# Six column panels with whole-slab tiles, a centring per block at the end, and the branch on the flag inside the fifth panel

## The chip, the cores and the metric

One Trainium2 chip, the program on 8 cores, each core with 640 of the 5120 rows of the result. The metric is the device time of the slowest core in microseconds (us). The kernel before takes 348.32 us (median of 3 runs, 347.99 to 348.35). Differences under about 0.2% (0.7 us) can't be told from no change.

## The reference, cut to what matters

```
h   = relu(layernorm(x))                     # x: 5120 x 64
e   = par0 * par1 * (diag[:, None] * h @ W) + h   # W_u, par_u for rows 0..2047, W_i, par_i for the rest
r   = adj @ (adj.T @ e)                      # adj: 5120 x 5120 float32, some 105 MB
out = (r - mean(r)) * rsqrt(var(r) + 1e-5) * gamma + beta + h
x1  = x + out
...                                          # second network: prunes edges of adj by a threshold
return x1 + second_network(relu(layernorm(x1)), adj)
```

The second network adds nothing where the greatest magnitude of `adj` is so small that no edge passes its threshold. The kernel computes a flag from that maximum and runs the second network (`both_layers`) only if it is 1. With these inputs it is 0, so only x1 is computed and stored.

## The kernel before, in words

Each core computes its own 640 rows of x1 (five blocks of 128 rows). For that it must read all of `adj` once: `adj.T @ e` needs every row. `adj` stands in memory as 8 slabs of five row blocks, the core's own slab first, each slab cut into column panels (`PANELS` = 2048, 1536, 1024, 512). For one panel after another the core streams all 40 row blocks through a ring of `SLOTS` = 5 tiles; `TILES` says how many row blocks a tile holds. A tile crosses slab borders where it must and is then loaded in several pieces (`pieces`).

Per tile the engines do this. SP waits until the slot is free (`tile_used`, raised by TensorE after its last product of the tile) and issues the loads (L1664), all on one queue. TensorE waits for the landing, turns the core's own blocks (`turn_own`, L1886, first tiles of a panel only; ScalarE copies them to `turned`, L1716) and multiplies each block with the embedding `emb` into a bank of PSUM that holds the panel's part of `adj.T @ e` (`products`, L1894, chunks of 512 columns, two halves of the partitions side by side). When a panel is complete, ScalarE copies the sum out (L1726), TensorE turns it (`turn_edge`, L1922, L1924), VectorE reads it into `edge` (L1811), and TensorE multiplies it with `turned` into the rows of `adj @ (...)` (`row_products`, L1934), two columns of 128 in each of the next panel's tiles. In the first panel TensorE and VectorE also make the embedding, in `PARTS` = 5 parts of 8 blocks (L1757 to L1778, L1868, L1875).

After the last tile nothing is left to stream, and what follows runs in sequence: the last panel's copy, turn, read and row products, a copy of the rows (L1739, L1844), a product with the centring matrix (`centre`, L1977), squares (L1742), their sum and the variance (L1848, L1849), the root (L1745), the reciprocal with a Newton step (L130, L123 to L125), five scaled additions (L1856), and the store of the result (L1677).

VectorE takes the greatest magnitude of each panel's `turned` (`greatest`, L1798) and, in the last panel, makes the flag from it (`flag`, L1816, a turn on TensorE at L1968, L1820, L1822). Only after the block of instructions has ended on all engines does every engine load the flag (`values_load`, L2038) and branch (L2041): with the flag at 0 they jump past the whole code of `both_layers` to a last block in which SP waits for the store.

```
edges_left = nc.values_load(k.flag[0:1, 0:1], min_val=0, max_val=1)
with nc.If(edges_left > 0):
    both_layers(k)
with nc.Block() as block:
    @block.sync
    def _(sp):
        sp.wait_ge(k.first_stored, 16)
```

Of the kernel before, what the change touches and what calls it, by code (L numbers as in the profile page):

```python
# [20 lines left out]
P = 128  # L21
# [15 lines left out]
PANELS = (2048, 1536, 1024, 512)  # L37
PANEL_AT = tuple(sum(PANELS[:n]) for n in range(len(PANELS)))
CHUNKS_OF = tuple(cols // BANK for cols in PANELS)


TILES = ((1, 1) + (2,) * 19, (2,) * 20, (4,) * 10, (4, 4) + (8,) * 3 + (4, 2, 2))
TILE = max(max(sizes) * cols for sizes, cols in zip(TILES, PANELS))
SLOTS = 5
PARTS = 5
PART = NB // PARTS

ROW_SHARE = (0, 2, 2, 2)
# [3 lines left out]
def units():  # L52

    return [(panel, sum(sizes[:n]), sizes[n]) for panel, sizes in enumerate(TILES) for n in range(len(sizes))]

# [11 lines left out]
def loads():  # L67

    counts, out = [0] * SLOTS, []
    for u, (_, first, n) in enumerate(UNITS):  # L70
# [9 lines left out]
PART_AT = {u: max(0, first + PER) // PART for u, (panel, first, n) in enumerate(UNITS)  # L80
           if panel == 0 and (first == 0 or first % PART == PER and first + PER < NB)}
# [27 lines left out]
class Chain:  # L109


    def __init__(self, eng, sem):
        self.eng, self.sem, self.n = eng, sem, 0
# [1453 lines left out]
class OwnRows:  # L1567


    def __init__(self, k):  # L1570
# [6 lines left out]

        self.turned = [m.new(f"own_turned{r}", [P, max(PANELS[r::2]) // P, OWN]) for r in range(2)]
        emb_at = m.take(4 * NB * D)
        self.emb = m.at("own_emb", emb_at, [P, NB, D])  # L1580

        self.h2_t = m.at("own_h2_t", emb_at, [P, OWN])
# [5 lines left out]
        h_t_at = [m.take(4 * BANK) for j in range(2)]  # L1588
        self.h_t = [m.at(f"own_h_t{j}", h_t_at[j], [D, BANK]) for j in range(2)]

        self.wide = [m.at(f"own_wide{j}", h_t_at[j], [P, BANK]) for j in range(2)]
        self.rest = m.new("own_rest", [P, OB, D])

        self.edge = [m.at(f"own_edge{r}", x_at + r * 4 * PANELS[0] // P * D, [P, max(PANELS[r::2]) // P, D]) for r in range(2)]
        self.ident = m.new("own_ident", [P, P])
        self.fold, self.centre = m.new("own_fold", [P, D]), m.new("own_centre", [P, D])

# [6 lines left out]
        self.greatest, self.top = m.new("own_greatest", [P, len(PANELS)]), m.new("own_top", [P, 1])  # L1604
# [3 lines left out]
def own_rows(k):  # L1608
# [15 lines left out]
    h2_out, h2_back, h2_var, h2_root = k.sem("own_h2_out"), k.sem("own_h2_back"), k.sem("own_h2_var"), k.sem("own_h2_root")  # L1624
    h2_squared = k.sem("own_h2_squared")
# [16 lines left out]
    def edges_before(panel):  # L1642

        return sum(len(banks) for banks in PANEL_BANKS[:panel])

    def groups_before(panel):

        return OB * (PANEL_AT[panel] // BANK)
# [456 lines left out]
```

## Time and profile before

| what | value |
|---|---|
| median of 3 runs | 348.32 us |
| the profiled execution, its own time | 350.18 us |
| its span on the slowest core (core 2) | 348.3 us; 1.9 us lie outside it |
| spans of the 8 cores | 342.5 to 348.3 us |
| TensorE busy | 267.8 us (77%) |
| VectorE, ScalarE busy | 68.0 us, 39.6 us |
| moved by the DMA engines | 106.75 MB, 306 GB/s over the span |

The page divides the span into 40 slices and gives each engine's busy share in them, and the rate of the DMA engines; the chain of waits follows the work that ended last backwards to what released it. TensorE is "PE" in the rows, its weight loads "PEld", VectorE "DVE", ScalarE "ACT", SyncE "SP" (its instruction queue "SPq"). A product of float32 operands stands in the trace as two records. The two records of one half run beside those of the other half.

### The profile page before, as it was taken

The numbers are of one execution on the slowest core, as the hardware profiler recorded it, in microseconds if no ns is written. First come the engines' busy times: TensorE is split into PE (matmuls) and PEld (weight loads), VectorE is DVE, ScalarE is ACT, GpSimd is POOL, SyncE is SP. The second block draws the span as 40 slices with busy tenths as digits, with TensorE's granted clock in tenths as the row PEclk, the third lists the DMA queues.
The fourth block names the chain that finished last, engine by engine and source line by source line (L and its number), as shares of the span: only waits on it lengthen the run. The fifth ranks groups of instructions, "written<-read, shape, count | busy, mean of one in ns | idle before, by whom it ended". The sixth has DMA issues, their size and how long they took to land.

```text
span 348.3 us, 3035 instructions; the slowest of 8 cores (342.5 to 348.3 us)
## 1 busy us (share of the span) xinstructions
PE 267.8 (77%) x1323; PEld 112.7 (32%) x1323; DVE 68.0 (20%) x102; ACT 39.6 (11%) x75; POOL 1.7 (0%) x11
## 2 busy tenths in 40 slices
PE   0777899877967975779999667575999968798870
PEld 0634534224215321434333112113443322333230
DVE  4388801001000930011700000000051000040013
ACT  1325301001001000523000000002410000300010
POOL 1000000000000000000000000000000000000000
PEclk9999999988895899999999998987899998999896
DMA  7999999999999999999999999999999999999300
GB/s 180 319 337 339 335 332 313 339 331 317 338 337 330 330 325 334 322 340 329 325 308 339 331 335 325 334 344 327 341 334 333 331 340 326 331 338 334 129 0 27
DMA packets 12548, 106.75 MB, mean 306 GB/s; under 512 B 1392, under 2 KB 1648, under 8 KB 5104
## 3 DMA queue, kind: packets, MB, share of 16 engines
q1 hardware_dynamic: 12528, 106.49, 92.3%
q8 instruction: 12, 0.20, 0.2%
q14 instruction: 8, 0.07, 0.1%
HBM read 106.32 MB, written 0.16 MB: 306 GB/s over the span
## 4 chain that ended last, share of the span: by engine, by line
DMA 52%; PE 37%; DVE 5%; ACT 3%; issue 1%; SPq 1%; DVEq 0%; ACTq 0%
DMA own_ring<-slab 52%; PE ps L1894 23%; PE ps L1886 6%; PE ps L1934 4%; PE ps L1875 2%; ACT own_turned L1716 2%; DVE own_edge L1811 1%; ACT own_h_t L1705 1%; PE ps L1924 1%; PE ps L1868 1%; PE ps L1922 1%; DVE own_squares L1760 0%; DVE own_centred L1759 0%; DVE own_var L1761 0%; PE ps L1977 0%
## 5 line engine op out<-in xcount | busy, mean ns | idle before, releaser
L1894 PE MATMUL ps<-own_ring,own_emb 128*64 128x512 f32 x800 | 193.5, 629 | 37.5 <-DMA own_ring<-slab 35.8
L1894 PEld LDWEIGHTS ps<-own_ring,own_emb 128*64 128x64 f32 x800 | 56.8, 143 | 157.2 <-issue 96.1
L1886 PE MATMUL ps<-own_ident,own_ring 128*128 128x128 f32 x200 | 31.9, 310 | 20.4 <-DMA own_ring<-slab 15.7
L1886 PEld LDWEIGHTS ps<-own_ident,own_ring 128*128 128x128 f32 x200 | 24.4, 156 | 32.3 <-issue 14.8
L1811 DVE COPY own_edge<-ps 128x512 f32<-128x512 f32 (+1 forms) x6 | 3.6, 602 | 152.3 <-PE ps L1922 149.8
L1716 ACT ACTIVATE own_turned<-ps 128x512 f32<-128x512 f32 x50 | 27.9, 595 | 39.7 <-PE ps L1886 39.3
L1798 DVE TENSOR_REDUCE own_greatest<-own_turned 128x1 f32<-128x10240 f32 (+3 forms) x4 | 27.3, 6817 | 17.2 <-ACT own_turned L1716 17.2
L1934 PE MATMUL ps<-own_turned,own_edge 128*64 128x320 f32 x160 | 25.0, 435 | 2.7 <-DVE own_edge L1811 2.7
L1726 ACT ACTIVATE own_wide<-ps 128x512 f32<-128x512 f32 x6 | 3.4, 596 | 172.8 <-PE ps L1894 172.8
L1776 DVE TENSOR_TENSOR own_h<-ps,own_small 128x512 f32<-128x512 f32 x5 | 3.5, 691 | 71.6 <-PE ps L1875 71.5
L1934 PEld LDWEIGHTS ps<-own_turned,own_edge 128*64 128x64 f32 x160 | 11.1, 137 | 17.3 <-issue 8.6
L1875 PE MATMUL ps<-own_small,own_h_t 64*128 64x64 f32 x80 | 11.7, 304 | 3.7 <-ACT own_h_t L1705 3.7
L1705 ACT ACTIVATE own_h_t<-ps 64x512 f32<-64x512 f32 x10 | 5.4, 584 | 65.1 <-PE ps L1868 65.1
L1875 PEld LDWEIGHTS ps<-own_small,own_h_t 64*128 64x128 f32 x80 | 10.9, 216 | 5.2 <-ACT own_h_t L1705 5.2
L1868 PE MATMUL ps<-own_ident,own_emb 128*64 128x128 f32 x40 | 6.1, 304 | 4.0 <-DMA own_ring<-slab 4.0
L1868 PEld LDWEIGHTS ps<-own_ident,own_emb 128*64 128x64 f32 x40 | 4.6, 123 | 6.9 <-DMA own_ring<-slab 5.8
L1757 DVE TENSOR_REDUCE own_mean<-own_x 128x8 f32<-128x512 f32 x5 | 3.4, 684 | 4.5 <-DMA own_x<-x_turned 4.4
L1820 DVE TENSOR_REDUCE own_top_one<-ps 1x1 f32<-1x128 f32 x1 | 0.3, 279 | 19.6 <-PE ps L1968 19.6
L1760 DVE TENSOR_TENSOR own_squares<-own_centred 128x512 f32<-128x512 f32 x5 | 3.5, 692 | 0.2
L1759 DVE TENSOR_TENSOR own_centred<-own_x,own_mean 128x512 f32<-128x512 f32 x5 | 3.5, 692 | 0.2
L1767 DVE TENSOR_TENSOR own_centred<-own_centred,own_root 128x512 f32<-128x512 f32 x5 | 3.5, 692 | 0.2
L1778 DVE TENSOR_TENSOR own_emb<-own_emb,own_h 128x512 f32<-128x512 f32 x5 | 3.5, 691 | 0.2
(43 smaller groups left out, 32.9 us busy)
## 6 DMA issues: line engine op xcount, KB each, us to landing
own_ring<-slab SPq DMA_DIRECT2D x19, 2048.0 KB, 22.6
own_ring<-slab SPq DMA_DIRECT2D x20, 1536.0 KB, 19.5
own_ring<-slab SPq DMA_DIRECT2D x17, 1024.0 KB, 20.5
own_ring<-slab SPq DMA_DIRECT2D x10, 768.0 KB, 17.1
own_ring<-slab SPq DMA_DIRECT2D x8, 512.0 KB, 18.1
own_ring<-slab SPq DMA_DIRECT2D x2, 1280.0 KB, 15.8
own_x<-x_turned SPq DMA_DIRECT2D x5, 256.0 KB, 12.9
own_ring<-slab SPq DMA_DIRECT2D x4, 256.0 KB, 17.8
```

Of the source, the lines that this page charges most:

```text
L1705: nc.scalar.activation(o.h_t[j][:], k.bank(HT_BANKS[j], rows=slice(0, D)), ACT.Copy).then_inc(ht_copied, 1)
L1716: nc.scalar.activation(o.turned[panel % 2][:, q * PER:(q + 1) * PER, b * P:(b + 1) * P], k.bank(TURN_BANKS[n % 2]).rearrange("p (m c) -> p ...
L1759: link(nc.vector.tensor_tensor(o.centred[:], x, mean.unsqueeze(2).to_broadcast(shape), ALU.subtract))
L1760: link(nc.vector.tensor_tensor(o.squares[:], o.centred[:], o.centred[:], ALU.mult))
L1767: link(nc.vector.tensor_tensor(o.centred[:], o.centred[:], rstd.unsqueeze(2).to_broadcast(shape), ALU.mult))
L1798: nc.vector.tensor_reduce(o.greatest[:, panel:panel + 1], rows, AX.X, ALU.max, apply_absolute_value=True)\
L1811: nc.vector.tensor_copy(by_chunk, turned).then_inc(edge_read, 1)
L1868: done = nc.tensor.transpose(k.bank(HT_BANKS[j], P, m * P, slice(0, D)), o.emb[:, part * PART + j * PER + m, :], o.ident[:])
L1875: done = nc.tensor.matmul(k.bank(HW_BANK, D, n * D), o.h_t[n // PER][:, n % PER * P:(n % PER + 1) * P], o.w[0 if users else 1], start=True ...
L1886: done = nc.tensor.transpose(k.bank(TURN_BANKS[n % 2], P, m * P), tile(u)[:, at, c:c + P], o.ident[:])
L1894: return nc.tensor.matmul(k.bank(PANEL_BANKS[panel][q // 2], rows=slice(D * half, D * half + D)), o.emb[:, b, :], tile(u)[:, at, q * BANK: ...
L1934: done = nc.tensor.matmul(k.bank(bank, ROW_COLS, rows=slice(D * h, D * h + D)), o.edge[panel % 2][:, j + h, :], o.turned[panel % 2][:, j + ...
```

## The change

`PANELS` becomes (1024, 1024, 1024, 1024, 768, 256), worked in chunks of 512, 384 (fifth panel) and 256 columns (sixth). A tile is now one whole slab, five row blocks, in one load, except for the first two tiles (2 and 3 blocks) and the last two (3 and 2 blocks); the ring has still five slots, each now as large as the largest tile (five blocks of 1024 columns). The embedding is made in 8 parts of 5 blocks; its product is issued one tile ahead of its use. Each panel's `row_products` are put at named tiles (`ROWS_AT`).

The sixth panel's own blocks are loaded right after the fifth's, so that the greatest magnitude of both is taken in one reduction (`greatest(BESIDE)`) and the flag can be made while the fifth panel streams. The stream ends its first part after the tile (4, 15), the fourth of the fifth panel (`EARLY`); SP has by then issued five tiles more. All engines then load the flag and branch, and the rest of the stream (`end`) stands in both parts of the branch: ahead of `both_layers` in one, alone in the other.

At the end, centring is folded into the turn of the panel's sum (`centre2`, `centre`); the rows of the first five panels are copied out during the sixth panel (`COPY_ROWS_AT`) and put back by block into five banks with a product with `fold` (`fold_rows`); the sixth panel's row products are added by block to these banks, and ScalarE squares and sums each block as it comes. The waits on the x parts, the copies and the sums are the same in kind.

```diff
-PANELS = (2048, 1536, 1024, 512)
+PANELS = (1024, 1024, 1024, 1024, 768, 256)
...
-TILES = ((1, 1) + (2,) * 19, (2,) * 20, (4,) * 10, (4, 4) + (8,) * 3 + (4, 2, 2))
+CHUNK = (512, 512, 512, 512, 384, 256)
+BESIDE = len(PANELS) - 2
 SLOTS = 5
-PARTS = 5
+TILE = OB * max(PANELS)
+PARTS = CORES
...
 def units():
+    out = [(0, 0, 2), (0, 2, 3)] + [(0, first, OB) for first in range(OB, NB, OB)]
+    for panel in range(1, BESIDE):
+        out += [(panel, first, OB) for first in range(0, NB, OB)]
+
+    out += [(BESIDE, 0, OB), (BESIDE + 1, 0, OB)]
+    for panel in (BESIDE, BESIDE + 1):
+        out += [(panel, first, OB) for first in range(OB, NB - OB, OB)]
+        out += [(panel, NB - OB, OB)] if panel == BESIDE else [(panel, NB - OB, 3), (panel, NB - 2, 2)]
+    return out
...
+EARLY = UNITS.index((BESIDE, 3 * OB, OB)) + 1
+EDGE_AT = [(panel, OB) for panel in range(1, len(PANELS))]
+ROWS_AT = {(panel, (2 + j) * OB): (2 * j, 2) for panel in range(1, len(PANELS)) for j in range(PANELS[panel - 1] // P // 2)}
+COPY_ROWS_AT, FOLD_AT = (len(PANELS) - 1, 5 * OB), (len(PANELS) - 1, 6 * OB)
...
+    def sync_stream(sp):
+        for u in range(min(EARLY + SLOTS, len(UNITS))):
...
+            load_tile(sp, u)
+
+    def sync_end(sp):
+        for u in range(EARLY + SLOTS, len(UNITS)):
+            load_tile(sp, u)
+
+        sp.wait_ge(x1_ready, OB)
+        sp.dma_start(k.out_v, o.rest[:]).then_inc(k.first_stored, 16)
...
+    def scalar_end(act):
+        scalar_units(act, range(EARLY, len(UNITS)))
+        for b in range(OB):
+
+            act.wait_ge(h2_done, b + 1)
+            nc.scalar.activation(o.squares[:, b, :], k.bank(H2_BANKS[b], D), ACT.Square, accum_out=o.h2_ssq[:, b:b + 1])\
+              .then_inc(h2_squared, 1)
+        act.wait_ge(h2_squared, OB)
+        nc.scalar.activation(o.h2_sd[:], o.h2_ssq[:], ACT.Sqrt, bias=o.eps[:], scale=1.0 / D).then_inc(h2_root, 1)
...
+    def vector_end(dve):
...
+        for b in range(OB):
+
+            dve.wait_ge(h2_squared, b + 1)
+            if b == OB - 1:
+                link(nc.vector.tensor_scalar(tmp, ssq[:], 1.0 / D, LN_EPS, ALU.mult, ALU.add))
+                link(nc.vector.reciprocal(inv[:], tmp))
+            link(nc.vector.tensor_tensor(o.centred[:, b, :], k.bank(H2_BANKS[b], D), o.gamma, ALU.mult))
+
+        dve.wait_ge(h2_root, 1)
+        link(nc.vector.tensor_tensor(inv[:], sd[:], inv[:], ALU.mult))
+        link(nc.vector.scalar_tensor_tensor(tmp, inv[:], -0.5, sd[:], ALU.mult, ALU.mult))
+        link(nc.vector.scalar_tensor_tensor(inv[:], tmp, 1.5, inv[:], ALU.add, ALU.mult))
...
+    def tensor_end(pe):
+        tensor_units(pe, range(EARLY, len(UNITS)))
+        turn_edge(pe, LAST)
+
+        pe.wait_ge(edge_read, len(PANELS))
+        for b in range(OB):
+            for m in range(PANELS[LAST] // P):
+                done = nc.tensor.matmul(k.bank(H2_BANKS[b], D), o.turned[LAST][:, m, b * P:(b + 1) * P],
+                                        o.edge[LAST % 2][:, m, :], start=False, stop=True, skip_group_check=True)
+            done.then_inc(h2_done, 1)
...
     k = Kernel(nc, ins, out)
-    own_rows(k)
+    end = own_rows(k)
 
     edges_left = nc.values_load(k.flag[0:1, 0:1], min_val=0, max_val=1)
     with nc.If(edges_left > 0):
+        end()
         both_layers(k)
-    with nc.Block() as block:
-        @block.sync
-        def _(sp):
-
-            sp.wait_ge(k.first_stored, 16)
-
+    with nc.Else():
+        end()
```

TensorE around the flag, before (the last tiles, L1968 the turn of the maximum, L1924 to L1977 the end, L2038 the load of the flag):

```order
258 L1894 MATMUL ps<-own_ring_155,own_emb 64x512 [waits own_tile_loaded3]
259 L1894 MATMUL ps<-own_ring_155,own_emb 64x512
260 L1968 MATMUL ps<-own_ident,own_top 1x128 [waits own_top_ready]
261 L1924 MATMUL ps<-own_fold,own_wide_168 128x64 [waits own_edge_read,own_edge_out]
262 L1924 MATMUL ps<-own_fold,own_wide_168 128x64 x3
263 L1934 MATMUL ps<-own_turned_158,own_edge_171 64x320 [waits own_copied,own_edge_read]
264 L1934 MATMUL ps<-own_turned_158,own_edge_171 64x320 x7
265 L1977 MATMUL ps<-own_centre,own_h_t 128x64 [waits own_h2_out]
266 L1977 MATMUL ps<-own_centre,own_h_t 128x64 x4
267 L1657 UNCONDITIONAL_BRANCH
268 L2038 TENSOR_LOAD flag [waits barrier_Pool_Activation_PE_DVE_SP_release]
269 L2042 COMPARE_AND_BRANCH
```

And now, at the tile (4, 15):

```order
251 L1922 MATMUL ps<-own_ring_154,own_emb 64x384 [waits own_tile_loaded2]
252 L1922 MATMUL ps<-own_ring_154,own_emb 64x384 x9
253 L1947 MATMUL ps<-own_turned_158,own_edge_171 64x320 [waits own_copied,own_edge_read]
254 L1947 MATMUL ps<-own_turned_158,own_edge_171 64x320 x3
255 L1990 MATMUL ps<-own_ident,own_top 1x128 [waits own_top_ready]
256 L2005 UNCONDITIONAL_BRANCH
257 L2109 TENSOR_LOAD flag [waits barrier_Pool_Activation_PE_DVE_SP_release]
258 L2113 COMPARE_AND_BRANCH
```

The turn of the maximum, the load of the flag and the branch have moved ahead of the last tiles.

SP now, from the last loads ahead of the branch to the loads behind it (a load's width is per partition: 3840 is five blocks of 768 columns):

```order
50 L1674 DMA own_ring_152<-slab 128x3840 [waits own_tile_used]
51 L1674 DMA own_ring_153<-slab 128x3840 [waits own_tile_used]
52 L1674 DMA own_ring_154<-slab 128x1280 [waits own_tile_used]
53 L2005 UNCONDITIONAL_BRANCH
54 L2109 TENSOR_LOAD flag [waits barrier_Pool_Activation_PE_DVE_SP_release]
...
633 L2028 UNCONDITIONAL_BRANCH
634 L1674 DMA own_ring_155<-slab 128x1280 [waits own_tile_used]
635 L1674 DMA own_ring_156<-slab 128x1280 [waits own_tile_used]
```

The last seven loads stand behind the branch; rows 55 to 632 are the other part of it.

TensorE now, the last two tiles and what follows them in the part that runs:

```order
9753 L1922 MATMUL ps<-own_ring_155,own_emb 64x256 [waits own_tile_loaded3]
9754 L1922 MATMUL ps<-own_ring_155,own_emb 64x256 x2
9755 L1922 MATMUL ps<-own_ring_156,own_emb 64x256 [waits own_tile_loaded4]
9756 L1922 MATMUL ps<-own_ring_156,own_emb 64x256
9757 L1936 MATMUL ps<-own_centre,own_wide_168 128x64 [waits own_edge_read,own_edge_out]
9758 L1936 MATMUL ps<-own_centre,own_wide_168 128x64
9759 L1999 MATMUL ps<-own_edge_171,own_turned_157 128x64 [waits own_edge_read]
9760 L1999 MATMUL ps<-own_edge_171,own_turned_157 128x64 x9
```

The turn has two products instead of four, and ten products of 64 columns stand where eight of 320 and five of 64 columns stood.

## Rows read from the trace of the kernel before

**Rows 1.** Spans and mean granted clock of three of the eight cores

```profile
core 0: 342.5 us, clock 0.924
...
core 2: 348.3 us, clock 0.936
...
core 5: 346.9 us, clock 0.927
```

**Rows 2.** The page: rate in 40 slices, DMA queues, packets

```profile
GB/s 180 319 337 339 335 332 313 339 331 317 338 337 330 330 325 334 322 340 329 325 308 339 331 335 325 334 344 327 341 334 333 331 340 326 331 338 334 129 0 27
DMA packets 12548, 106.75 MB, mean 306 GB/s; under 512 B 1392, under 2 KB 1648, under 8 KB 5104
...
q1 hardware_dynamic: 12528, 106.49, 92.3%
```

**Rows 3.** Stretches of core 2: engines' busy us (records), clock, DMA share, GB/s

```profile
200.00:240.00 40.00, 25.56 (x96) 6.76 (x96) 0.00 (x0) 1.09 (x2) 0.00 (x0) 0.90 1.00 335
...
320.00:324.00 4.00, 1.90 (x14) 0.77 (x12) 0.00 (x0) 0.00 (x0) 0.00 (x0) 1.00 0.98 342
324.00:328.00 4.00, 4.00 (x14) 1.12 (x10) 0.00 (x0) 0.00 (x0) 0.00 (x0) 0.57 0.32 128
328.00:332.00 4.00, 4.00 (x20) 1.15 (x16) 0.00 (x0) 0.00 (x0) 0.00 (x0) 1.00 0.00 0
```

**Rows 4.** The chain that ended last, its last part: start, us, what

```profile
323.36 8.81 PE ps L1894 x32
332.19 0.61 ACT own_wide L1726
...
332.85 1.12 PE ps L1924 x8
...
334.52 2.40 PE ps L1934 x16
...
341.89 0.59 DVE own_rest L1856 x3
```

**Rows 5.** Timeline, SP: the store of the result

```profile
342.50 0.35 SPq L1677 DMA_DIRECT2D own_out<-own_rest  x1
```

**Rows 6.** DMA queues and issues in 344.2 to 347.9 us; issues of the whole span

```profile
q14 instruction: 4, 0.03, 3.3%
q8 instruction: 1, 0.02, 1.7%
...
own_out<-own_rest SPq DMA_DIRECT2D x1, 160.0 KB, 1.8
```

**Rows 7.** Timeline, the flag on TensorE and VectorE

```profile
332.08 0.27 PE L1968 MATMUL ps<-own_ident,own_top 128*1 128x128 f32 x1
332.38 0.28 DVE L1820 TENSOR_REDUCE own_top_one<-ps 1x1 f32<-1x128 f32 x1 [19.62 <-PE ps L1968]
332.70 0.14 DVE L1822 TENSOR_SCALAR flag<-own_top_one 1x1 int32<-1x1 f32 x1
```

**Rows 8.** Groups of instructions by form: records, busy us, mean ns, idle before

```profile
L1977 PE MATMUL ps<-own_centre,own_h_t 128*128 128x64 f32 x10 | 1.3, 280 | 0.6 <-DVE own_h_t L1844 0.6
...
L1739 ACT ACTIVATE own_h_t<-ps 128x320 f32<-128x320 f32 x1 | 0.4, 437 | 4.2 <-PE ps L1934 4.2
...
L1811 DVE COPY own_edge<-ps 128x256 f32<-128x256 f32 x1 | 0.4, 425 | 1.2 <-PE ps L1924 1.2
...
L130 DVE RECIPROCAL own_root<-own_root 128x5 f32<-128x5 f32 x1 | 0.2, 191 | 0.0
...
L1856 DVE SCALAR_TENSOR_TENSOR own_rest<-own_centred,own_root,own_rest 128x64 f32<-128x64 f32 x5 | 1.1, 280 | 0.0
...
L1798 DVE TENSOR_REDUCE own_greatest<-own_turned 128x1 f32<-128x5120 f32 x1 | 5.5, 5487 | 3.1 <-ACT own_turned L1716 3.1
```

**Rows 9.** Timeline, TensorE: a landed tile and its row products; a half-clock tile; a wait

```profile
264.44 1.25 PE L1934 MATMUL ps<-own_turned,own_edge 128*64 128x320 f32 x8
265.51 3.60 PE L1894 MATMUL ps<-own_ring,own_emb 128*64 128x512 f32 x16
...
285.58 5.35 PE L1894 MATMUL ps<-own_ring,own_emb 128*64 128x512 f32 x16 [2.94 <-DMA own_ring<-slab]
...
219.71 2.80 PE L1894 MATMUL ps<-own_ring,own_emb 128*64 128x512 f32 x12 [1.70 <-DMA own_ring<-slab]
```

**Rows 10.** DMA queues in 219.6 to 220 us

```profile
q8 instruction: 1, 0.02, 15.2%
```

More of the change, by code:

```diff
@@ new lines, in load_tile @@
+    def load_tile(sp, u):
+        panel, first, n = UNITS[u]
+        if u >= SLOTS:
+            sp.wait_ge(tile_used, u - SLOTS + 1)
+        for slab, b, at, size in pieces(first, n):
+            sp.dma_start(tile(u)[:, at:at + size, :], o.slab_v[slab][panel][:, b:b + size, :])\
+              .then_inc(loaded[u % SLOTS], 16)
+    def sync_stream(sp):
+        for u in range(min(EARLY + SLOTS, len(UNITS))):
+            if u < PARTS:
+                sp.dma_start(o.x[:, blocks(u), :], o.x_v[:, blocks(u), :]).then_inc(x_loaded[u], 16)
+            if u == 0:
+                sp.dma_start(o.small[:], i["small"]).then_inc(weights, 16)
+            load_tile(sp, u)
@@ new lines, in turn_own, with products @@
+    def turn_own(pe, u):
+        for n, b, at, q in own_groups(u):
+            at_least(pe, own_copied, n - 1)
+            for m in range(CHUNK[UNITS[u][0]] // P):
+                c = q * CHUNK[UNITS[u][0]] + m * P
+                done = nc.tensor.transpose(k.bank(TURN_BANKS[n % 2], P, m * P), tile(u)[:, at, c:c + P], o.ident[:])
+            done.then_inc(own_turned, 1)
+    def products(pe, u):
+        panel, first, n = UNITS[u]
+        cols, chunks = CHUNK[panel], CHUNKS_OF[panel]
+        for at in range(n):
+            b = first + at
+            if panel == 0 and b % PART == 0:
+                pe.wait_ge(e_ready, b // PART + 1)
+            for q in range(chunks):
+                half = q if chunks == 2 else b % 2
+                done = nc.tensor.matmul(k.bank(PANEL_BANK[panel], cols, rows=slice(D * half, D * half + D)),
+                                        o.emb[:, b, :], tile(u)[:, at, q * cols:(q + 1) * cols],
+                                        start=b == (0 if chunks == 2 else half), stop=True, skip_group_check=True)
+        done.then_inc(tile_used, 1)
@@ new lines, in row_products @@
+    def row_products(pe, panel, first, count):
+        pe.wait_ge(edge_read, panel + 1)
+        pe.wait_ge(own_copied, groups_before(panel + 1))
+        for j in range(first, first + count, 2):
+            for n, bank in enumerate(ROW_BANKS):
+                for h in range(2):
+                    done = nc.tensor.matmul(k.bank(bank, ROW_COLS, rows=slice(D * h, D * h + D)),
+                                            o.edge[panel % 2][:, j + h, :],
+                                            o.turned[panel][:, j + h, n * ROW_COLS:(n + 1) * ROW_COLS],
+                                            start=panel == 0 and j == 0, stop=True, skip_group_check=True)
+        if first + count == PANELS[panel] // P:
+            done.then_inc(rows_done, 1)
@@ L1981, in select_own @@
+    return end
 def select_own(k):
```

510 lines of the change are left out of this document (238 added, 272 removed).

## The prediction

> **What bounds the kernel now.** First the spans of the cores [rows 1]: 342.5 to 348.3 us, so what is said of core 2 holds for all within some us. Then the rate in slices [rows 2]: from the second slice to the 37th it stands between 308 and 344 GB/s. The loads bound the kernel: 106.75 MB must come, and the main queue's packets took 92.3% of the span, 321.5 us of each of 16 engines. TensorE waits for tiles, not they for it (in the stretch from 200 us it is busy 25.56 of 40 us while the DMA share is 1.00 [rows 3]). The end is different. The stretches at the end [rows 3] show the DMA share fall from 0.98 to 0.32 and to 0.00 by 328 us; the span ends at 348.3. So some 20 us come after the loads, and in them the chain of waits [rows 4] and the timeline [rows 5] show three pieces: TensorE's products of the last tiles until 332.2 (323.36 + 8.81), 4.1 us behind the loads; a chain of small steps until the store is issued at 342.50, 10.3 us; and 5.8 us from there to the end, of which the store itself needs 1.8 [rows 6]. In the rest, five packets of code come in over the instruction queues [rows 6]: the flag is loaded and the engines jump past a large piece of code.
>
> The profiled execution took 350.18 us, its span is 348.3, and the median of the runs is 348.32. The sum below is in the profiled span; the median is taken to lie where the span does, 1.86 below the execution's own time.
>
> **The loads.** The bytes stay. The packets grow: 80 loads of tiles become 50 in SP's order, and fewer are short. The rate hardly hangs on this (335 GB/s with 12 KB pieces, 342 near the end with short ones [rows 3]); against it stand eight x loads of 1280 bytes per partition instead of five of 2048. I take 1.0 us off (bounds 0 and 2): the last loads land at 327.1. The deeper ring changes nothing where the share is 1.00 already.
>
> **Panels, tiles and embedding.** The panels' sums are turned in six pieces as before, with products by `centre2` in place of turns, and the embedding comes in smaller parts, all on TensorE, VectorE and ScalarE beside loads; a slab of 1024 columns takes 2.62 MB / 332 GB/s = 7.9 us to come and ten chunks of TensorE at 0.45 us (3.60 us for eight [rows 9]), 4.5 us, plus 1.1 of row products. Nothing, while the queue is full. Cover gone, the turning of own blocks would cost most: it is only at a panel's start, with five slots behind it.
>
> **The branch inside the stream.** TensorE stops after tile (4, 15). Ahead of the jump: the turn of the maximum, its reduction and the flag, 332.08 to 332.84 = 0.8 us [rows 7]; the maximum itself (5120 elements, 5.5 us [rows 8]) is over before, as own blocks of both panels come three tiles earlier. Then barrier, load of the flag, jump and code: at most the 342.85 to 348.3 of the present end, 5.5, less some 0.3 of the last barrier. That makes 6.0 us with idle queues. Here the code must come through engines that are full of loads. The lower bound of that extra is 0. The one view of it in mid-stream: a code packet started in 219.6 to 220 us [rows 10], when TensorE had been without work for 1.6 us (it was idle for 1.70 until 219.71 [rows 9]), so it may have been under way that long. I take 1.5 us more, 7.5 in all; the upper bound is the queue ahead, four tiles.
>
> The five code packets right behind the present jump [rows 6] show that the jump fetches its target. The Trainium skill ("Runtime: NRT & Kernel Launch", Instruction fetch mechanics) has the rule that prefetch is sequential, so that a taken branch out of the window stalls for a fetch: it speaks against a branch inside the stream, and the rows agree. Without a fetch the stop would be under the 5.9 us of the next paragraph and the sum 1.6 less.
>
> What is queued behind the stop: SP has five tiles out by then, so loads go on. A tile of 768 columns is 1.97 MB, 5.9 us. Tile (4, 15) is worked in 3.2 (ten chunks of 384: 3.60 x 10/8 x 384/512 = 3.4, 3.2 without the pipeline's end) and 1.1 of row products, so the stop begins 4.3 after its landing, and (4, 35) lands 4 x 5.9 - 4.3 = 19.4 after the stop's begin. Until then TensorE has (4, 20), (4, 25), (4, 30) to do: 4.3 + 4.3 + 3.2 = 11.8. After an idle time the granted clock has fallen to its lower level, 1.2 GHz, for some us (a mean of 0.57 in 324 to 328 us, after a wait [rows 3]); a tile that followed a wait of 2.94 took 5.35 instead of 3.60 [rows 9], so I add 1.7. The stop may last 19.4 - 13.5 = 5.9 us for free; 7.5 costs 1.6.
>
> **The last panel.** From the landing of (4, 35) 35 blocks of 131 KB are left, 4.6 MB, 13.8 us. TensorE has: (4, 35) 3.2; the products of 35 blocks at 0.21, 7.5; the turn of the fifth panel's sum, six records, 0.7; three pairs of row products at 1.08 (eight records of 320 columns [rows 9]), 3.2; five products with `fold`, 1.1 (ten records of 64 columns took 1.3 with their first latency [rows 8]). 15.7 us, 1.9 more than the loads. With the 1.6 above TensorE ends 3.5 behind the loads, at 330.6. Now it is 4.1 behind, so the smaller last tiles give back little: the work on the fifth panel has moved there. SP's last loads wait on tiles (5, 10) and (5, 15), each some 3 us ahead of need.
>
> **The chain of small steps**, now 10.3 us from the last product. After it: the copy out, 256 columns, 0.4 (320 take 0.437 [rows 8], 512 took 0.61 [rows 4]); the turn, four records instead of eight (1.12 [rows 4]), 0.6; the read of 128 columns, 0.3 (256 take 0.425 [rows 8]); twenty records of 64 columns, 20 x 0.11 + 0.3 = 2.5, where now eight products of 320 take 2.40 [rows 4], two copies of rows 0.5 and five products 1.3; the last block's square 0.25; VectorE's scale, reciprocal and product with gamma 0.7 beside the root (0.19 the reciprocal [rows 8]); three small steps 0.6; five additions 1.1 [rows 8]; seven hand-overs at 0.05 to 0.08, 0.5. Together 7.0, that is 3.3 less. The four earlier squares and products with gamma run beside TensorE.
>
> **The end** after the store is issued: 1.8 for the store [rows 6] and some 0.6 for the barrier and the closing jumps, 2.4 instead of 5.8. Bounds: 2.2, and 5.8 if the jump out of the branch's other part fetched code as well; it goes to the next instruction, so I take the low one.
>
> **Sum.** 327.1 + 3.5 + 7.0 + 2.4 = 340.0 us.
>
> **The rivals.** *TensorE keeps up* (0.17): the stop is under 5.9 and the last panel's small pieces overlap better, so it ends 0.6 behind the last loads: 337.1. For it speaks that the clock need not fall and that the last landings are spread out (share 0.32 over the last 4 us [rows 3]); against it the 15.7 us of work.
>
> *The fetch waits for one queued load* (0.13). Each engine has eight pieces of each tile; if a code packet waits until a tile's pieces ahead of it are moved, the stop is 5.9 longer than 6.0, 11.9, and TensorE is 6.0 + 1.9 behind: 344.4. "DMA: Bandwidth & Descriptors" of the Trainium skill (Queues, rings and completion order) says that an engine drains a whole packet of some 9 to 17 descriptors before it goes to another queue, which speaks for this. For it also: rows 9 and 10 give only a lower bound. Against: in mid-stream no wait of TensorE stands out for code.
>
> *The fetch waits for the queue* (0.07): code comes behind all that is queued, up to four tiles, 23.6 us. Then the loads behind the branch are not issued before the queue is dry, and TensorE stands before four landed tiles. Each us of stop beyond 5.9 moves the end by one: 340.0 holds 7.5, so from a stop of 16 us on the kernel is slower than before (over 349.0), and 29.6 us would give 362. The place is the code fetch behind L2113; nothing in the trace excludes it, since all fetches in mid-stream are made ahead.
>
> *It does nothing* (0.02): terms that miss cancel the gain, with a stop of 15 us or a second stop of 3 to 4 us at the end where the engines leave the branch: 347.6 to 349.0. The remaining 0.61 is the forecast, in which TensorE's clock in the last tiles is the largest open term: one tile at the lower level costs 1.7, two 3.4.
>
> **How the numbers follow.** The forecast's own range is 338 to 343.5 (loads 1, stop 1.5, clock 3.4, steps 0.5). *Keeps up* (337.1) belongs into the range, with 1 us for the loads; of *one queued load* (344.4) the most. I give 336.5 to 345.5; beyond it lie the queue rival, no effect and the wings, 0.2. Faster by over 0.2%, what a measurement can tell from no change: 0.61 + 0.17 + 0.13 = 0.91; within 0.2%: 0.02; slower: 0.07.
>
> **What would show it.** The DMA share stays near 1.00 from 20 us to the last 4, also around the branch; a gap there means the stop was over 16 us. TensorE's gap after tile (4, 15) should be 6 to 9 us, and TensorE continuously busy from it to the last tile. The last product should come 2 to 5 us after the last loads, the store 7 after it, the end 2.4 after that. The prediction is wrong if TensorE is waiting for the last tile, if the stop is over 10 us, or if code packets and a pause follow the store.

## The result, and the profile after

The changed kernel takes **355.64 us** (median of 10 runs, 352.97 to 357.88); the kernel before, beside it on the same chip, 348.23 (346.83 to 350.29). The ratio is **1.020** with a 95% interval of 1.016 to 1.024: slower by 2.0%, where 340.0 us was forecast, faster than before. The ten runs of the kernel before spread by 1.0%, so the 0.2% given ahead of the prediction as the smallest difference that can be told is too fine; the intervals beside the ratios hold. The profiled execution took 353.42, 2.2 below the median, where that of before lay 1.9 above its own; so the two profiles differ by less than the two medians.

The spans of three of the eight cores, which lie between 347.2 and 351.3 us [rows 1 are those of before]:

```profile
core 4: 347.2 us, clock 0.939
core 6: 350.8 us, clock 0.940
core 7: 351.3 us, clock 0.945
```

The page of core 7, granted clock, DMA share and rate in 40 slices of 8.8 us [rows 2]:

```profile
PEclk9999999989999899899999899999989999559997
DMA  7999999999999999999999999999999999944630
GB/s 172 329 343 333 313 338 334 338 346 331 335 329 345 336 331 340 329 335 324 338 328 338 338 338 345 336 331 338 340 328 332 339 336 325 333 147 147 194 109 19
```

Up to slice 35 the rate is that of before. Then it halves, with 44 us still to go, and the clock is at its lower level for two slices. The stretches show who stopped (busy time of PE, PEld, DVE, ACT, POOL, then clock, DMA share, GB/s) [rows 3]:

```profile
290.00:300.00 10.00, 3.98 (x27) 1.62 (x23) 1.73 (x4) 0.00 (x0) 0.00 (x0) 0.94 0.98 325
300.00:310.00 10.00, 1.54 (x2) 0.29 (x3) 0.00 (x0) 0.00 (x0) 0.00 (x0) 0.50 0.99 318
310.00:320.00 10.00, 9.38 (x44) 5.31 (x45) 0.00 (x0) 0.00 (x0) 0.00 (x0) 0.71 0.31 107
320.00:330.00 10.00, 10.00 (x65) 5.92 (x62) 0.00 (x0) 0.49 (x1) 0.00 (x0) 1.00 0.44 144
330.00:340.00 10.00, 10.00 (x85) 8.04 (x83) 1.05 (x2) 0.44 (x1) 0.00 (x0) 1.00 0.65 196
```

From 300 to 310 TensorE does two records while the loads run at 0.99. From 310.62 on it is TensorE that is never idle and the loads that are: the five tiles issued ahead of the branch are in, and SP's next loads wait for `tile_used`. The bound has changed sides, from loads to TensorE. Its timeline around the branch:

```profile
292.54 1.25 PE L1947 MATMUL ps<-own_turned,own_edge 128*64 128x320 f32 x8
293.71 0.27 PE L1990 MATMUL ps<-own_ident,own_top 128*1 128x128 f32 x1
302.94 1.54 PE L1922 MATMUL ps<-own_ring,own_emb 128*64 128x384 f32 x2 [8.96 <-issue]
310.62 5.64 PE L1922 MATMUL ps<-own_ring,own_emb 128*64 128x384 f32 x17 [6.13 <-issue]
```

The stop has **two pauses**: 8.96 us from the turn of the maximum, two product records, then 6.13 more; 16.6 us from 293.98 to 310.62. On all eight cores the pauses are 8.7 to 9.8 and 4.7 to 6.1. "issue" says that TensorE waited for nothing that the profile shows. What it lacked was code, as the packets of 294 to 312.5 us suggest (queue, packets, MB, share):

```profile
q1 hardware_dynamic: 504, 5.55, 89.9%
q14 instruction: 8, 0.07, 1.3%
q8 instruction: 3, 0.05, 1.0%
```

The times of the three larger packets (q8, 16 KB) fit the two pauses. The first starts at 300.43, ahead of the first record at 302.94; the second at 308.19, ahead of the record at 310.62; the third at 312.08. That q8 carries TensorE's code is read from this fit; the packets name no engine.

The end of core 7 [rows 4, 5]:

```profile
340.74 1.51 PE L1922 MATMUL ps<-own_ring,own_emb 128*64 128x256 f32 x10
342.72 0.66 PE L1936 MATMUL ps<-own_centre,own_wide 128*128 128x64 f32 x4 [0.47 <-ACT own_wide L1729]
343.76 2.44 PE L1999 MATMUL ps<-own_edge,own_turned 128*128 128x64 f32 x20 [0.38 <-DVE own_edge L1779]
349.05 0.35 SPq L1690 DMA_DIRECT2D own_out<-own_rest  x1
```

The last product ends at 342.25, the store is issued 6.8 us later, and the span ends 2.2 us after that (7.0 and 2.4 were forecast).

I use four pieces from here on, each a mean over the eight cores of a profiled execution, worked out from its trace: when the last packet of the loads ends, how far the last product of a tile ends behind it, from there to the store's issue, from there to the end of the span. The last column is the median over all runs of what an execution took beyond the span of its slowest core. The times of kernels are compared only where they were measured on one chip, since the chips differ: the kernel before took 343.39 us (median) beside e1 to e4, 348.14 beside a0 to e7, 342.57 beside e8 to e11.

```
kernel                      last load  product behind  to store  to end   span   outside
before                        327.3        1.9           10.35     5.9    345.4     1.8
changed                       336.0        4.7            6.9      2.2    349.8     2.1
e1 end first, then branch     321.5        4.3            6.9      7.2    339.9     3.9
e2 target moved by 8          325.8        4.6            7.2      2.2    339.8     2.2
e3 one tile ahead             332.1        4.7            6.8      2.2    345.9     1.8
e4 taken part first           321.7        4.3            6.8      6.6    339.4     3.2
a0 changed, again             336.5        4.7            7.0      2.2    350.4     2.0
e5 end as before              325.7        4.4            6.95     6.1    343.1     3.6
e6 and (4, 35) split          323.9        3.3            6.9      6.1    340.1     3.8
e7 padded, one tile earlier   331.1        4.7            7.1      2.2    345.1     2.1
e8 rows left out              320.1        2.45           7.1      6.1    335.7     1.8
e9 target moved by 1          332.6        4.9            7.1      2.2    346.8     2.1
e10 equal last panels         320.9        3.6           11.2      6.2    341.9     1.8
e11 nothing queued            338.5        4.5            6.9      2.2    352.1     1.8
```

"Target moved by 8" counts transposes; each is two records. Before, seven of the cores have the last product 1.4 to 1.7 us behind the last load; only core 2, whose page the prediction read, has 4.1.

### The profile page after: what moved, and what is told of

Its sections match the earlier page's. It is cut to its first block and busy times, and to the rows that moved or that the text cites. A ratio compares the mean times of both kernels' runs of the same rounds, so it can differ in the third digit from the quotient of the medians.

```text
span 351.3 us, 3322 instructions; the slowest of 8 cores (347.2 to 351.3 us)
## 1 busy us (share of the span) xinstructions
PE 271.5 (77%) x1425; PEld 126.6 (36%) x1425; DVE 74.2 (21%) x148; ACT 42.4 (12%) x98; POOL 2.5 (1%) x15
## 5 line engine op out<-in xcount | busy, mean ns | idle before, releaser
L1922 PE MATMUL ps<-own_ring,own_emb 128*64 128x512 f32 (+2 forms) x880 | 196.1, 586 | 49.7 <-DMA own_ring<-slab 29.1
L1922 PEld LDWEIGHTS ps<-own_ring,own_emb 128*64 128x64 f32 x880 | 67.8, 143 | 158.6 <-issue 106.5
L1721 ACT ACTIVATE own_turned<-ps 128x512 f32<-128x512 f32 (+2 forms) x55 | 28.2, 556 | 25.9 <-PE ps L1909 25.8
L1831 DVE TENSOR_REDUCE own_greatest<-own_turned 128x1 f32<-128x5120 f32 x5 | 27.4, 5476 | 0.0
L1742 ACT ACTIVATE own_h_t<-ps 64x512 f32<-64x512 f32 (+1 forms) x16 | 6.0, 424 | 23.0 <-PE ps L1890 23.0
L1809 DVE TENSOR_TENSOR own_h<-ps,own_small 128x320 f32<-128x320 f32 x8 | 3.9, 492 | 19.0 <-PE ps L1899 19.0
L1933 PEld LDWEIGHTS ps<-own_centre,own_wide 128*128 128x128 f32 x38 | 4.6, 191 | 3.4 <-issue 3.4
L1933 PE MATMUL ps<-own_centre,own_wide 128*128 128x128 f32 x38 | 5.6, 288 | 0.0
L1792 DVE TENSOR_TENSOR own_centred<-own_x,own_mean 128x320 f32<-128x320 f32 x8 | 3.9, 492 | 0.3
L1800 DVE TENSOR_TENSOR own_centred<-own_centred,own_root 128x320 f32<-128x320 f32 x8 | 3.9, 492 | 0.3
## 6 DMA issues: line engine op xcount, KB each, us to landing
own_ring<-slab SPq DMA_DIRECT2D x1, 1536.0 KB, 13.1
```

The source lines that it names most:

```text
L1721: nc.scalar.activation(o.turned[panel][:, q * m:(q + 1) * m, b * P:(b + 1) * P], k.bank(TURN_BANKS[n % 2], CHUNK[panel]).rearrange("p (m c ...
L1742: nc.scalar.activation(o.h_t[j][:], k.bank(HT_BANKS[j], rows * P, rows=slice(0, D)), ACT.Copy).then_inc(ht_copied, 1)
L1792: link(nc.vector.tensor_tensor(o.centred[:], x, mean.unsqueeze(2).to_broadcast(shape), ALU.subtract))
L1800: link(nc.vector.tensor_tensor(o.centred[:], o.centred[:], rstd.unsqueeze(2).to_broadcast(shape), ALU.mult))
L1809: link(nc.vector.tensor_tensor(o.h[:], k.bank(HW_BANK, PART * D).rearrange("p (b d) -> p b d", d=D), o.diag[:, b].unsqueeze(2).to_broadcas ...
L1831: nc.vector.tensor_reduce(o.greatest[:, panel:panel + 1], rows, AX.X, ALU.max, apply_absolute_value=True)\
```

## The experiments

**e1.** The stream and its end in one piece, the branch last.

```
-    edges_left = nc.values_load(...)
-    with nc.If(edges_left > 0):
-        end()
-        both_layers(k)
-    with nc.Else():
-        end()
+    end()
+    edges_left = nc.values_load(...)
+    with nc.If(edges_left > 0):
+        both_layers(k)
```

> The whole stream runs without a break, and the flag is loaded and the jump made after the store, as before the change; panels, tiles and the end by blocks stay as changed. If the code fetches at the jump inside the stream are the cause: TensorE's pause after tile (4, 15) falls from 16.9 us to under 2, the last loads land at 326 to 328 us instead of 337.7, the last product comes 2 us after them, the store 6.8 us after that, and the end 5.8 us after the store: a span of 341 to 342, a ratio to before of 0.98. If instead the five-block tiles, the last panel's work or the deeper ring cost the time: the span stays at 349 or more.

345.04 us, ratio 1.004 (1.002 to 1.007), where 0.98 was expected. The pause behind (4, 15) is down to 1.0 us, and TensorE still ends 4.3 us behind the loads instead of 2, so the lateness is not the stop's alone. The gain was lost again at the end: `end()` waits for the store, and only then come the flag, the jump and its code. The span ends 7.2 us after the store's issue, and an execution takes 3.9 us more than its span instead of 1.8.

**e2.** Eight unused transposes behind `both_layers`, in the branch's first part, which is not executed, so the target of the jump moves by 16 records.

```
         both_layers(k)
+        with nc.Block() as block:
+            @block.tensor
+            def _(pe):
+                for _ in range(4):
+                    nc.tensor.transpose(k.bank(0, P), k.ident[:], k.ident[:])
+                    nc.tensor.transpose(k.bank(1, P), k.ident[:], k.ident[:])
```

> Eight turns of TensorE that never run are added behind the second network in the part of the branch that is not taken, so TensorE's code behind the jump begins some 20 instructions further on. If the second pause (6.1 us after two records) is the end of a piece of code that was reached right after the jump: it disappears, the first pause of 9 us stays, the span falls by 5 to 7 us to about 345, a ratio to before of 0.99 to 1.00. If the second pause belongs to something else (the tile not landed, a wait of another engine): both pauses stay, ratio 1.02.

344.72 us, ratio 1.005 (1.003 to 1.008), where 0.99 to 1.00 was expected. Of what is executed, only the place of the jump's target differs from the change. Its core 7:

```profile
291.94 0.27 PE L1990 MATMUL ps<-own_ident,own_top 128*1 128x128 f32 x1
300.66 4.78 PE L1922 MATMUL ps<-own_ring,own_emb 128*64 128x384 f32 x20 [8.45 <-issue]
305.27 1.24 PE L1947 MATMUL ps<-own_turned,own_edge 128*64 128x320 f32 x8
```

The second pause is gone, the first is not. Where the target stands in the code decides on the second. The packets of q8 on this core agree: one starts at 298.08, in the pause, one at 304.80 while TensorE works, and the next only at 320.54.

**e3.** SP issues one tile ahead of the branch instead of five (`range(EARLY + 1)`), the rest behind it.

> SP issues one tile instead of five beyond (4, 15) ahead of the branch, the rest behind it, so the queue of loads runs dry in the pause. It will be slower as a whole. If a code fetch waits behind the core's own queued loads: TensorE's pauses fall from 9.0 and 6.1 us to some 5 and 3, as in the idle queue at the end of the kernel before (3.4 us from the jump). If the fetch is slow for another reason (the memory busy with the other cores, or the distance of the jump): both pauses stay within 1 us.

351.1 us in one run. Both pauses shrink, to 5.0 to 5.5 and 1.7 to 3.3 us on the eight cores: a fetch is slower with the core's own loads queued. With so few tiles ahead the loads stop, so nothing is gained.

**e4.** The sense of the flag is turned, so that the part that is executed stands first and no jump is taken ahead of it.

```
-            link(nc.vector.tensor_scalar(k.flag[:], o.top_one[:], NO_EDGE_BELOW, None, ALU.is_ge))
+            link(nc.vector.tensor_scalar(k.flag[:], o.top_one[:], NO_EDGE_BELOW, None, ALU.is_lt))
...
+    with nc.If(none_left > 0):
+        end()
+    with nc.Else():
+        end()
+        both_layers(k)
```

> The flag's sense is turned round, so the part that runs follows the branch directly in the code, and the jump past the second network comes at its very end, after the store has landed. If only the jump's fetch costs: TensorE's pause after (4, 15) is 2 to 3 us (flag, barrier, load of the flag), no second pause, the last loads land at 327, and the end comes 5.5 to 6.5 us after the store instead of 2.2: a span of 341 to 342.5, ratio 0.98. If a conditional branch costs the pause whatever its target: the pause stays near 9 us and the span at 345 or more.

345.07 us, ratio 1.006 (1.003 to 1.009), where 0.98 was expected. The stop is 1.8 us. A part of what is saved returns at the end, where the engines jump over the other part: 6.6 us from the store's issue to the end instead of 2.2, and 3.2 us outside the span instead of 2.1. TensorE ends 4.3 us behind the loads, as in e1.

**a0.** The change again, for the second chip.

> The changed kernel once more, so that it and the kernels of this call are timed on one chip. Expected by every theory: 1.02 times the kernel before (1.016 to 1.024 measured), two pauses of TensorE behind tile (4, 15), 8.7 to 9.8 and 4.7 to 6.1 us, the last product 4 to 6 us behind the last loads.

354.49 us, ratio 1.018 (1.014 to 1.022). The pauses are 8.4 to 9.5 and 4.5 to 5.4 us, and the last product comes 4.7 behind the loads. This repeats the first result.

**e5.** e1 with the wait for the store moved back behind the branch, as in the kernel before.

```
                 sync_end(sp)
-                sp.wait_ge(k.first_stored, 16)
...
     with nc.If(edges_left > 0):
         both_layers(k)
+    with nc.Block() as block:
+        @block.sync
+        def _(sp):
+            sp.wait_ge(k.first_stored, 16)
```

> Six panels and the stream in one piece, the flag, the jump and the wait for the store at the end in the order of the kernel before. Theory (gain of the small steps 3.4 us, TensorE's end 4 to 5 us behind the loads instead of 1.6 to 4.1, end after the store 5.8 as before): 0.993 to 0.998 of the kernel before, the last product 4 to 5 us after the last loads, small steps 6.8 to 7.0, 5.7 to 6.0 from the store's issue to the end. Rival (the six panels themselves are dearer beside the loads, e1's end was not what cost): 1.00 to 1.005, as e1. By the steps of my prediction (TensorE 1.9 behind, small steps 3.3 shorter, end 5.8): 0.985 to 0.99.

348.27 us, ratio 1.001 (0.998 to 1.004): no difference from the kernel before, in the rival's range and not in the theory's. This is the panels, the tiles and the epilogue by block without the moved branch. The small steps give 3.4 us, and 2.5 are lost at once: the last product ends 4.4 behind the loads instead of 1.9. But the spans did get shorter, which the rival does not have: that of the slowest core is 344.9 us (median of the runs) for 346.3 before, and what lies outside the span grew from 1.8 to 3.6 and took it back. Why it grew is open; e8 and e10 end with the same branch and have 1.8. Core 6, from the stop's place on:

```profile
294.77 0.27 PE L1990 MATMUL ps<-own_ident,own_top 128*1 128x128 f32 x1
296.06 3.45 PE L1922 MATMUL ps<-own_ring,own_emb 128*64 128x384 f32 x20 [1.03 <-PEq L2005]
...
306.71 3.45 PE L1922 MATMUL ps<-own_ring,own_emb 128*64 128x384 f32 x20 [1.73 <-DMA own_ring<-slab]
312.98 6.19 PE L1922 MATMUL ps<-own_ring,own_emb 128*64 128x384 f32 x30 [2.82 <-DMA own_ring<-slab]
319.10 0.94 PE L1933 MATMUL ps<-own_centre,own_wide 128*128 128x128 f32 x6
...
328.95 1.33 PE L1959 MATMUL ps<-own_fold,own_h_t 128*128 128x64 f32 x10
330.21 1.51 PE L1922 MATMUL ps<-own_ring,own_emb 128*64 128x256 f32 x10
```

Tile (4, 35) is there at 312.98; from then on TensorE never waits and needs 18.7 us to 331.72, while the loads are done at 326.98, 14.0 after it. The two waits, 1.73 and 2.82, together 4.55 us, are all the room that a longer pause may use for nothing on this core; on the eight cores the waits come to 3.1 to 4.55, 3.8 on the mean.

**e6.** e5 with tile (4, 35) loaded as three and two blocks.

```
-        out += [(panel, NB - OB, OB)] if panel == BESIDE else [(panel, NB - OB, 3), (panel, NB - 2, 2)]
+        out += [(panel, NB - OB, 3), (panel, NB - 2, 2)]
```

> e5 with tile (4, 35) loaded as three and two blocks. If the lateness of TensorE comes from the whole-slab tile that has to be worked after its landing, the products of its first three blocks (1.9 us) move ahead of the landing: the last product comes 2.0 to 3.0 us behind the last loads, 0.987 to 0.993 of the kernel before. If it comes from the work of the last panel alone, with TensorE behind before (4, 35) lands: as e5, within 0.3%.

**345.83 us, ratio 0.993 (0.990 to 0.995)**: faster than both kernels. The lateness falls from 4.4 to 3.3 us (2.0 to 3.0 was expected), which is about half of the 2.4 that the medians differ by. The loads also end 1.8 us earlier (323.9 for 325.7): 1.2 of that is time in which their queue moved nothing (5.6 us up to the last landing instead of 6.8), 0.6 the packets' own time. This is a comparison of one execution of each.

**e7.** The change with the stop behind (4, 10) (`EARLY` from `2 * OB`) and ten times two unused transposes ahead of the target.

> The change with the stop one tile earlier, behind (4, 10), and 40 unused instructions ahead of the target of the jump, so that the target stands early in its code page. Theory (one fetch of 7 us with loads queued, a stop of 8.5 to 9.5 us in one piece; one tile more of cover is 1.6 us, and the last panel's work bounds behind it): 1.6 us under what e2 took (1.005), so 0.999 to 1.003, last product 4 to 5 us behind the last loads. Rival (the stop is what makes TensorE late at the end): 0.992 to 0.997. If the place in the page is hit badly: a second pause of 4 to 6 us, 1.01 or more.

349.96 us, ratio 1.007 (1.004 to 1.009), above the expected 0.999 to 1.003; there is one pause, but the extra tile of room bought nothing. Core 3:

```profile
292.40 0.27 PE L1990 MATMUL ps<-own_ident,own_top 128*1 128x128 f32 x1 [1.91 <-DVE own_top L1837]
301.66 6.14 PE L1922 MATMUL ps<-own_ring,own_emb 128*64 128x384 f32 x20 [9.00 <-issue]
```

The maximum is now the late one (1.91 us of waiting for VectorE), so the stop grows at its front by more than the 1.6 us that the extra tile was to give. Then TensorE is busy from 301.66 to 337.77 without a wait.

**e8.** e5 without the row products of the fifth panel at (5, 10) and (5, 15): this part of the computation is left out.

```
-            if (panel, first) in ROWS_AT:
+            if (panel, first) in ROWS_AT and (panel, first) not in ((LAST, 2 * OB), (LAST, 3 * OB)):
```

> e5 with the row products of the fifth panel at tiles (5, 10) and (5, 15) left out (16 records; part of the computation is not done). If TensorE's own work behind the landing of (4, 35) sets how late it ends: 2.2 us less, the last product 2.3 to 3.0 us behind the last loads instead of 4.8, 0.993 to 0.997 of the kernel before. If TensorE only waits for the loads there: as e5, 1.001, last product 4 to 5 us behind the last loads.

340.35 us, ratio 0.994 (0.992 to 0.996). With 16 records fewer, the last product comes 2.45 us behind the loads, instead of 4.4 in e5 and 4.3 in e1, which ran on this chip: TensorE's own work in the last panel sets its end, as expected. The fall of the ratio from e5's 1.001 overstates this, as e5 has 3.6 us outside its span and e8 1.8.

**e9.** e2 with one unused transpose instead of eight.

> The change with one unused transpose ahead of the jump's target instead of e2's eight. If the second pause comes from the end of a code page a few instructions behind the target: still two pauses, 8.4 to 9.5 and 4.5 to 6 us, and fewer than the two product records that now stand between them. If e2 lost the second pause for another reason (any code between the branch's test and its target, more time): one pause.

351.2 us in one run. Core 2:

```profile
291.54 0.27 PE L1990 MATMUL ps<-own_ident,own_top 128*1 128x128 f32 x1
308.37 6.03 PE L1922 MATMUL ps<-own_ring,own_emb 128*64 128x384 f32 x20 [16.56 <-issue]
```

No record is left between the pauses; they have grown together, 14.7 to 16.6 us on the eight cores, where e2's single pause is 8.2 to 9.3. This fits the end of a code page close behind the target: two records behind it in the changed kernel, at most none here with the target moved by two, and out of sight with a target moved by 16.

**e10.** e6 with a fifth and a sixth panel of 512 columns.

```
-PANELS = (1024, 1024, 1024, 1024, 768, 256)
-CHUNK = (512, 512, 512, 512, 384, 256)
+PANELS = (1024, 1024, 1024, 1024, 512, 512)
+CHUNK = (512, 512, 512, 512, 512, 512)
```

> e6 with fifth and sixth panel of 512 columns each. Theory: a block of 512 columns is 0.79 us of loads and 0.45 us of TensorE, so TensorE catches up in the last panel and ends 1.0 to 1.8 us behind the last loads instead of 3.3; the small steps behind it grow by 3 us (copy of 512 columns, eight records of the turn, forty of row products): 9.5 to 10.3 instead of 6.8. Sum 0.5 to 1.5 us above e6: 0.994 to 0.999 of the kernel before. Rival (what e6 gained is the ring's, loads waiting for slots of small tiles): the last loads land 1 to 2 us earlier as well, and it is as fast as e6 or faster, 0.985 to 0.993.

346.49 us, ratio 1.010 (1.006 to 1.015): slower than either theory had it. TensorE catches up, as its waits show (core 0), but does not end earlier, and the end pays:

```profile
318.46 2.79 PE L1922 MATMUL ps<-own_ring,own_emb 128*64 128x512 f32 x10 [1.07 <-DMA own_ring<-slab]
321.18 1.33 PE L1959 MATMUL ps<-own_fold,own_h_t 128*128 128x64 f32 x10
322.44 2.79 PE L1922 MATMUL ps<-own_ring,own_emb 128*64 128x512 f32 x10
325.91 1.10 PE L1936 MATMUL ps<-own_centre,own_wide 128*128 128x64 f32 x8 [0.69 <-ACT own_wide L1729]
327.54 7.92 PE L1999 MATMUL ps<-own_edge,own_turned 128*128 128x64 f32 x40 [0.52 <-DVE own_edge L1779]
```

`fold` at (5, 30) now lies between two landed tiles, and the last tile comes right behind it. The forty records take 7.92 us on this core, 4.68 on core 2, and the granted clock (the third figure from the end) tells them apart, here over 327 to 336 us of core 0:

```profile
327.00:336.00 9.00, 7.94 (x41) 7.73 (x40) 1.41 (x6) 1.73 (x11) 0.00 (x0) 0.58 0.01 2
```

On core 2 it is 1.00 in 328 to 333. From the last product to the store it is 9.8 us on five cores and 13.1 to 13.8 on the three others. The slowest core sets the time.

**e11.** The change with `range(EARLY)` in place of `range(min(EARLY + SLOTS, len(UNITS)))`, so that nothing is queued at the jump.

> The change with SP's loads issued ahead of the branch only up to tile (4, 15), so that nothing is queued when the engines jump. If queued loads slow the code's fetch: TensorE's jump takes 3.3 to 3.6 us, as the one of the kernel before, instead of 7.3. If the fetch in this place is slow for another reason: 7 us again. The time is no argument, since the loads stand still for the stop: 356 to 362 us.

358.4 us in one run. The DMA share behind the stop's begin is 0.03:

```profile
293.00:300.00 7.00, 1.14 (x9) 0.33 (x5) 0.42 (x2) 0.00 (x0) 0.00 (x0) 0.87 0.03 7
```

and TensorE's branch instruction (start, duration, in the trace's raw records) takes half as long:

```
changed   core 1 294.86 7.39   core 3 294.76 7.03   core 7 295.61 7.27   (eight cores: 7.03 to 8.07)
e2        core 2 292.01 6.53   core 7 293.87 6.73                        (6.53 to 7.57)
e11       core 0 295.77 3.83   core 2 292.60 3.37   core 7 294.69 3.75   (3.37 to 3.83)
```

This is the price of the jump alone: on the mean 3.6 us when nothing is queued, and 7.5 behind the core's own loads (7.3 in e9, which ran on e11's chip).

## Why the prediction was wrong, step by step

**The branch inside the stream** is the step that failed. "I take 1.5 us more, 7.5 in all": it was 16.9 on core 7, counted as there from the start of the maximum's turn. The step has two errors. The first is the extra for loaded queues. The 6.0 for idle queues was fair (a pause of 5.0 to 5.5 in e3, 0.3 more with the turn), but the extra is 3.5 to 4.0 us instead of 1.5: jumps of 7.5 in the change and 7.3 in e9 against 3.6 in e11, pauses of 9.1 in the change and 8.7 in e2 against 5.2 in e3. I had read it from a code packet in mid-stream [rows 9, 10] whose fetch was made ahead, so the row could only give a lower bound, and I took a value beside that bound. The second error is larger and had no term at all: the target lies at the end of a code page, and the next page comes in only after the jump has landed. That is 4.7 to 6.1 us more on the eight cores. e2 and e9 show that it hangs on the place of the target, e3 (1.7 to 3.3) that it grows with the queue. The page that I drew on, the Trainium skill's "Runtime: NRT & Kernel Launch", Instruction fetch mechanics, says that an engine fetches the next block of 256 instructions while it executes the current one, and that a taken branch to a target outside its window of two blocks must wait for the target's block. Both halves agree with e2 (one pause of 8.45 us, then a packet of code that comes at 304.80 without a pause) and with e9; I used the second half alone. The rivals: *one queued load* priced the stop at 11.9, under what it was, and too high for one fetch (8.5 to 9.6 us in e2 with the turn); *the queue* had the right sign, but its mechanism is excluded, since the jump was over after 7.3 us, at 302.9, while the loads queued ahead of it ran on until 313.9 (share 0.99 from 300 to 310). Its threshold ("from a stop of 16 us on" slower than before) was too high, as e2 is slower by 0.5% with a stop of about 9. Neither had two fetches.

**What the stop may cost for nothing** was put at 5.9 us, turn and flag included. e5's waits leave 3.8 on the mean (4.55 on core 6), beside a pause of 1.0 that it has at this place anyway. a0, whose last product comes at 341.2 on the mean, is 11.2 us behind e5 (330.1) for 14 us of pauses and a clock at its lower level behind them, and e2's single pause cost 4.5 against e1 (330.4 and 325.8). "Each us of stop beyond moves the end by one" held: e9's pauses are 7.0 longer than e2's on the mean (15.6 and 8.7), and its last product comes 7.2 later (337.5 and 330.4).

**The last panel** was the second miss: "15.7 us, 1.9 more than the loads". Without the stop it is 18.7 on core 6 of e5 (17.3 to 19.0 on the eight), and TensorE ends 4.4 behind the loads on the mean. The terms: products of 256 columns at 0.245 a block instead of 0.21 (1.2 us for 35; 1.51 - 0.3 for five in the last row of e5), the turn 0.9 for 0.7, `fold` 1.25 for 1.1, and 1.7 for the lower clock on (4, 35), which follows a wait of 2.8. I had named the clock as the largest open term and left it out of this sum. e8 shows that this work sets the end. And the reading of before was off: "now it is 4.1 behind" is core 2's, where the other seven have 1.4 to 1.7. The change lost 2.5 to 2.8 us here where the prediction gave it a gain of 0.6. One page of the slowest core can't tell what is normal.

**The loads** ended at 327.1 in the forecast; without a stop, 325.7 in e5, on a chip as fast as this one. "SP's last loads wait on tiles (5, 10) and (5, 15), each some 3 us ahead of need" missed the ring: its last slots hold tiles of 2 us, so behind the stop TensorE starves the loads, and both end late.

**The chain of small steps** (7.0; 6.9 measured) and **the end** (2.4; 2.2) were right, and the jump out of the branch's other part fetched nothing.

The sum with the measured terms: 340.0, + 9.6 for the stop (11.2 for 1.6), + 2.5 for the last panel (4.4 for 1.9), - 1.4 for the loads, - 0.2 for the end: 350.5, and a0's spans have a mean of 350.4. This only says where the time lies; it does not test anything, as the 11.2 is itself the difference of a0 and e5. a0's median of 354.49 is 4.1 higher, because the slowest core is some 2 us above the mean of the eight and 2.0 lie outside the span. Of the three edits, the epilogue by block gains 3.4, the panels with their whole-slab tile lose 2.5 to 3 of it (e5), and the moved branch gains 3.9 at the end (2.2 for 6.1) and loses 11.

What stays open: how much of e6's gain is the ring's, why the clock falls on three cores alone in e10's last forty records, and why e1, e5 and e6 take 3.6 to 3.9 us outside the span.

## What to carry to other kernels

A branch costs what its code costs to fetch, and that depends on what the core's own DMA queues hold at that time and on where the target stands in its page; at the end of a kernel, with empty queues, it was about half as dear here (3.3 to 4.6 us for 6.4 to 8.1). When work of TensorE is hidden behind loads, its slack is the sum of the waits in the stretch, not its idle share over the kernel, and whatever stops it there must be smaller than that. And when the last panel is made small to shorten what follows, the work left over from the panel before falls into it: count records, at the price of their own shape, against the bytes that still come.

## What the runs showed of the hardware that was not expected

A taken branch kept TensorE for 3.3 to 3.8 us with empty queues in the kernel before and in e11, for 4.1 to 4.6 at the end of e1, e4, e5, e6, e8 and e10, and for 6.4 to 8.1 us where SP had issued five tiles ahead (the change, a0, e2, e7, e9). "DMA: Bandwidth & Descriptors" of the Trainium skill (Queues, rings and completion order) has an engine take turns between its queues packet by packet. That agrees with some 4 us more for the code, where the loads queued ahead of it ran on for 18 us (on core 7 of the change, from 295.6 to 313.9). Two records' difference in where a target stands, made by code that is not executed, merged two pauses into one of 14.7 to 16.6 us, and 16 records' difference took the second away and with it 1.3% of the time (ratio 1.005 for 1.018 in a0). What an execution takes outside the profiled span is not the same for all kernels: 1.8 us (median) for the kernel before, 3.9, 3.6 and 3.8 for e1, e5 and e6, and again 1.8 for e8 and e10, which have the same branch at the end as e5. A span alone would have shown e5 as faster than the kernel before, by 1.4 us on the slowest core, where the times are equal.
